# Bias presets on VectorE for three of four chunks, distances on GpSimd, features added inside the loop, fold in column halves

### What does this kernel compute?

```python
def _gated_mlp(x, W1, b1, W2, b2, G1, g1, G2, g2):
    h = jax.nn.silu(x @ W1 + b1)
    h = jax.nn.silu(h @ W2 + b2)
    g = jax.nn.silu(x @ G1 + g1)
    g = jax.nn.sigmoid(g @ G2 + g2)
    return h * g
...
messages = _gated_mlp(bond_features, W1, b1, W2, b2, G1, g1, G2, g2)   # 400000 edges x 64
summed = jax.ops.segment_sum(messages, recv, num_segments=12500)      # recv is sorted
...
x = _layernorm(x + (x + summed), axis=-1)                              # 12500 nodes x 64
```

### Which lines change?

Bias: three of four chunks get the preset by VectorE's copy (chunks 0, 1 and 2 of a trip), and only the fourth keeps the bias matmuls. The distances `rel` are made by GpSimd, as integers; their indices are loaded trip by trip. The node features no longer wait in SBUF to be centred by VectorE: GpSimd multiplies a block of 128 nodes by 4 and adds it to the sums inside the loop. At the end the fold is cut into two column halves, ScalarE squares and copies out of PSUM, and VectorE normalizes every second group itself. At the start VectorE clamps only the first trip's bases, and GpSimd clamps the window starts.

```diff
+PRESETS = 3
...
         def norm(eng, f, source, normed):
...
-            def preset(biased):
-
-                dve.tensor_copy(p_second[0][:, :, :, :], bias_two[:, :, :].rearrange("p k (o d) -> p k o d", o=1)
+            def preset(s, biased):
+
+                dve.tensor_copy(p_second[s % 2][:, :, :, :], bias_two[:, :, :].rearrange("p k (o d) -> p k o d", o=1)
                                 .broadcast_to([P, 2, 2 * TILES, D])).then_inc(biased, 1)
...
                 if exists(c) and s % 2 == 1:
                     gated(c, s)
-                if s % 2 == 0 and exists(c) and exists(c + 2):
-                    preset(biased)
-                if s == 3 and exists(c + 1):
-                    if isinstance(j, int) and j == 0:
-                        dve.wait_ge(dst_t_in[1], 16)
-                    relative(j + 1)
+                if (s + 2) % BODY < PRESETS and exists(c) and exists(c + 2):
+                    preset(s, biased)
                 if exists(c + 1):
-                    if s == 3 or isinstance(j, int) and c == -1:
-                        dve.wait_ge(rel_ready, j + 1 + (s + 1) // BODY)
+                    if isinstance(j, int) and c == -1:
+                        dve.wait_ge(first_rel_ready, 1)
+                    if s == 3:
+                        dve.wait_ge(rel_ready, j + 1)
                     hot(s + 1, rel[:, bass.ds(c + 1, 1), :], onehot_ready)
                 if exists(c) and s == 0:
                     rel_extremes(j)
+                if isinstance(j, int) and c == 1:
+                    bases(slice(BODY, CHUNKS))
...
-                if not isinstance(j, int) or j > 0:
-                    if s == 2:
-                        centre_sum(j)
-                    if s == 3:
-                        centre(j)
...
# GpSimd
+            def add_nodes(b):
+
+                pool.wait_ge(x_t_in, b * 16 + 16)
+                pool.tensor_tensor(x_t[:, :], x_t[:, :], fours[:, :].broadcast_to([D, P]), ALU.mult).then_inc(x_scaled, 1)
+                cols = bass.ds(b * P, P)
+                pool.wait_ge(x_scaled, b + 1)
+                pool.wait_ge(sums_added, b * (2 * BODY) + 4)
+                pool.tensor_tensor(sums[0:D, cols], sums[0:D, cols], x_t[:, :], ALU.add).then_inc(x_added, 1)
+
+            def relative(j):
+
+                chunks = bass.ds(j * BODY, BODY)
+                pool.wait_ge(dst_t_in, j * 16 + 16)
+                pool.tensor_tensor(rel[:, chunks, :], dst_t[:, chunks, :],
+                                   base[:, chunks].rearrange("p (c o) -> p c o", o=1).broadcast_to([P, BODY, 2 * TILES]),
+                                   ALU.subtract).then_inc(rel_ready, 1)
...
+                if s == 1 and not (isinstance(b, int) and b == BLOCKS - 1):
+                    if isinstance(b, int) and b == 0:
+                        pool.wait_ge(base_ready, 2)
+                    relative(b + 1)
+                if s == 1:
+                    add_nodes(b)
...
# TensorE
-                for o in range(2 if s % 2 else 0):
+                for o in range(2 if s % BODY >= PRESETS else 0):
                     rows = slice(D * o, D * o + D)
                     for m in range(2):
                         pe.matmul(p_second[s % 2][D * m:D * m + D, o, :, :], bias_ones[rows, :],
...
-                    if s % 2 == 0:
-                        pe.wait_ge(biased, j * (BODY // 2) + (s // 2 + 2))
+                    if (s + 2) % BODY < PRESETS:
+                        pe.wait_ge(biased, presets(j, s + 2))
                     pe.wait_ge(gate_ready, c + 1)
                     second(s + 2, second_done)
...
+                        for o in range(2):
+                            nodes = slice(n * P + o * D, n * P + (o + 1) * D)
+                            last = pe.matmul(folded(f)[o * D:(o + 1) * D, b * D:(b + 1) * D], sums[:, nodes], fold[:, :],
+                                             start=True, stop=True, skip_group_check=True)
+                    last.then_inc(fold_done, 1)
...
# ScalarE, at the end
-                    act.wait_ge(y_ready, f + 1)
+                    act.wait_ge(fold_done, f + 1)
...
+                    act.activation(sq[f % 2][:, :, :].rearrange("p b d -> p (b d)"), folded(f), ACT.Square, scale=0.125)\
                        .then_inc(squared, 1)
+                    if not is_direct(f):
+                        act.activation(y[:, f * FINAL:(f + 1) * FINAL, :].rearrange("p b d -> p (b d)"), folded(f), ACT.Copy)\
+                           .then_inc(y_copied, 1)
```

More of the change, by code:

```diff
@@ L30 @@
 FINALS = BLOCKS // FINAL
-FOLD = D + D // 2
+DIRECT = 2
 EPS = 1e-5
@@ L82, in build @@
         iota = sb("iota", [P, WINDOW])
-        fold = sb("fold", [P, FOLD])
+        fold = sb("fold", [P, D])
         x_in = [sb(f"x_in{s}", [P, HALF]) for s in range(SLOTS)]
@@ L107, in build @@
         sums = sb("sums", [P, SUM_COLS])
-        x_n = sb("x_n", [P, BLOCKS, D])
-        x_sum = sb("x_sum", [P, BLOCKS])
+        x_t = sb("x_t", [D, P])
+        fours = sb("fours", [D, 1])
+        y = sb("y", [P, BLOCKS, D])
         sq = [sb(f"sq{s}", [P, FINAL, D]) for s in range(2)]
-        stat = sb("stat", [P, 4, BLOCKS])
+        stat = sb("stat", [P, 3, BLOCKS])
+        eps = sb("eps", [P, 1])
         warm = sb("warm", [1, 1])
@@ L116, in build @@
         p_second = [ps(f"p_second{s}", [P, 2, 2 * TILES, D]) for s in range(2)]
[L118 removed]
+        w1_in, w2_in, b1_in = sem("w1_in"), sem("w2_in"), sem("b1_in")
         x_loaded = [sem(f"x_loaded{s}") for s in range(SLOTS)]
[L120 to L122 removed]
+        dst_t_in = sem("dst_t_in")
+        firsts_in, starts_in, base_ready, starts_ready = sem("firsts_in"), sem("starts_in"), sem("base_ready"), sem("starts_ready")
+        fours_ready, x_t_in, x_scaled, x_added = sem("fours_ready"), sem("x_t_in"), sem("x_scaled"), sem("x_added")
+        eps_ready = sem("eps_ready")
         iota_ready, consts = sem("iota_ready"), sem("consts")
@@ L141, in build, with is_direct, directs, copies @@
         swept = sem("swept")
-        fold_done, y_ready = sem("fold_done"), sem("y_ready")
-        squared, summed, var_ready, std_ready = sem("squared"), sem("summed"), sem("var_ready"), sem("std_ready")
-        rstd_ready, normed, last_normed = sem("rstd_ready"), sem("normed"), sem("last_normed")
+        fold_done, y_copied = sem("fold_done"), sem("y_copied")
+        squared, summed, std_ready, rstd_ready = sem("squared"), sem("summed"), sem("std_ready"), sem("rstd_ready")
+        normed, direct_normed = sem("normed"), sem("direct_normed")
         stored = sem("stored")
         def folded(f):
-            return p_second[f // 2 % 2][:, f % 2, :, :].rearrange("p t d -> p (t d)")
-        def sweep(eng, chunk_work, sems, before=None, after=None, settle=None):
+            banks = [p[:, o, :, :].rearrange("p t d -> p (t d)") for p in p_second for o in range(2)]
+            banks += [p[:, o, :] for p in p_first for o in range(2)]
+            return banks[f % 8][:, 0:FINAL * D]
+        def is_direct(f):
+            return f % DIRECT == 1
+        def directs(f):
+            return sum(is_direct(g) for g in range(f + 1))
+        def copies(f):
+            return f + 1 - directs(f)
+        def sweep(eng, chunk_work, sems, before=None, after=None, settle=None, finish=None):
             eng.wait_ge(most_ready, 1)
             most = eng.value_load(most_outside[0:1, 0:1])
-            with eng.If(most > 0):
+            def work():
                 if before:
@@ L171, in sweep, with norm @@
                     after()
-        def norm(eng, f, normed):
+            if finish:
+                with eng.If(most < 1):
+                    finish()
+                with eng.Else():
+                    work()
+                    finish()
+            else:
+                with eng.If(most > 0):
+                    work()
+        def norm(eng, f, source, normed):
             cols = slice(f * FINAL, (f + 1) * FINAL)
-            eng.wait_ge(rstd_ready, f + 1)
-            eng.tensor_tensor(x_n[:, cols, :], x_n[:, cols, :],
-                              stat[:, 3, cols].rearrange("p (b o) -> p b o", o=1).broadcast_to([P, FINAL, D]),
+            eng.tensor_tensor(y[:, cols, :], source,
+                              stat[:, 2, cols].rearrange("p (b o) -> p b o", o=1).broadcast_to([P, FINAL, D]),
                               ALU.mult).then_inc(normed, 1)
@@ L186, in load_x, with load_dst_t, load_nodes @@
                   .then_inc(x_loaded[s], 16)
[L188 to L194, removed]
+            def load_dst_t(j):
+                part = bass.ds(j * BODY, BODY)
+                sp.dma_start(dst_t[:, part, :], dst_tiles[:, part, :]).then_inc(dst_t_in, 16)
+            def load_nodes(b):
+                sp.dma_start(x_t[:, :], x_nodes[:, bass.ds(b, 1), :].rearrange("d a n -> d (a n)")).then_inc(x_t_in, 16)
             load_x(0, 0)
+            load_x(0, 1)
+            load_dst_t(0)
             for h in range(2):
@@ L200, in _ @@
```

(166 more changed lines are left out.)

53 lines of the change are left out of this document (24 added, 29 removed).

### Where does the old version spend its time?

The page is one execution under the profiler, slowest core; times in us unless marked ns, Lnnn a source line. Parts: engine busy times, 40 slices in busy tenths (PEclk is TensorE's granted clock), DMA queues, the critical chain, the costliest instruction groups (busy, mean ns, idle before and its releaser), DMA issues.

```text
span 995.0 us, 98251 instructions
## 1 busy us (share of the span) xinstructions
PE 973.7 (98%) x41763; PEld 754.2 (76%) x41765; DVE 864.8 (87%) x1928; ACT 833.6 (84%) x1208; POOL 294.9 (30%) x823
## 2 busy tenths in 40 slices
PE   7999999999999999999999999999999999999977
PEld 4677777777777777777777777777777777777767
DVE  6789888888988889889898898888888889888858
ACT  5788888888888888888888888888888888888844
POOL 5222232222322222222222222232222322322224
PEclk9999999999999999999999999999999999999989
DMA  6533343333333434433334343343333333333303
GB/s 218 185 111 110 106 114 106 109 113 105 112 110 107 114 106 108 113 106 114 106 107 114 106 111 110 106 114 107 109 112 105 112 109 108 114 105 110 112 2 130
DMA packets 60671, 111.40 MB, mean 112 GB/s; under 512 B 7281, under 2 KB 9457, under 8 KB 60530
## 3 DMA queue, kind: packets, MB, share of 16 engines
q1 hardware_dynamic: 59922, 111.02, 38.8%
q10 hardware_dynamic: 736, 0.20, 0.1%
HBM read 107.98 MB, written 3.21 MB: 112 GB/s over the span
## 4 chain that ended last, share of the span: by engine, by line
PE 97%; DVE 1%; issue 1%; DMA 0%; ACTq 0%; ACT 0%; DVEq 0%
PE p_second L595 37%; PE p_first L576 35%; PE p_first L607 18%; PE p_second L587 4%; PE p_second L688 2%; DMA bias_two<-b_second 0%; DVE base L453 0%; DVE p_second L374 0%; PE p_first L554 0%; ACTq L307 0%; DVE x_n L176 0%; DVE stat L530 0%; DVE msg L369 0%; DVE stat L532 0%; DVE x_n L525 0%
## 5 line engine op out<-in xcount | busy, mean ns | idle before, releaser
L281 POOL TENSOR_TENSOR sums<-sums,staged 128x48 f32 x784 | 271.7, 347 | 676.1 <-DVE staged L400 609.1
L595 PE MATMUL p_second<-w2g,hidden 64*64 64x64 f32 x25088 | 451.7, 219 | 5.6 <-issue 4.8
L595 PEld LDWEIGHTS p_second<-w2g,hidden 64*64 64x64 f32 x25088 | 439.8, 135 | 11.5 <-issue 4.9
L317 ACT ACTIVATE hidden<-p_first,b1g 128x1024 f32<-128x1024 f32 x392 | 438.8, 1119 | 3.4 <-PE p_first L576 3.3
L607 PEld LDWEIGHTS p_first<-onehot,msg 64*64 64x64 f32 x12544 | 268.8, 134 | 207.9 <-issue 192.7
L576 PE MATMUL p_first<-x_in,w1g 64*64 64x512 f32 x3136 | 424.1, 599 | 1.0 <-DMA x_in<-x_edges 0.9
L321 ACT ACTIVATE silu<-p_second 128x512 f32<-128x512 f32 x392 | 234.1, 597 | 128.2 <-PE p_second L595 103.2
L369 DVE SCALAR_TENSOR_TENSOR msg<-gate,silu 128x512 f32<-128x512 f32 x392 | 271.3, 692 | 71.4 <-ACT gate L322 64.6
L607 PE MATMUL p_first<-onehot,msg 64*64 64x48 f32 x12544 | 260.1, 217 | 2.4 <-DVE msg L369 2.1
L362 DVE TENSOR_TENSOR onehot<-iota,rel 128x384 f32<-128x384 f32 x392 | 234.2, 597 | 14.5 <-DVE rel L434 2.3
L374 DVE COPY p_second<-bias_two 128x1024 f32<-128x1024 f32 x196 | 238.6, 1217 | 2.5 <-DMA bias_two<-b_second 2.5
(11 more groups left out here) (48 smaller groups left out, 106.1 us busy)
## 6 DMA issues: line engine op xcount, KB each, us to landing
x_in<-x_edges SPq DMA_DIRECT2D x392, 256.0 KB, 2.7
x_n<-x_nodes SPq DMA_DIRECT2D x7, 448.0 KB, 4.7
out<-x_n SPq DMA_DIRECT2D x14, 224.0 KB, 1.9
dst_t<-dst_tiles SPq DMA_DIRECT2D x1, 1552.0 KB, 7.7
dst_first<-dst_firsts SPq DMA_DIRECT2D x2, 98.0 KB
w1g<-w_first ACTq DMA_DIRECT2D x1, 64.0 KB, 3.6
bias_two<-b_second ACTq DMA_DIRECT2D x1, 64.0 KB, 4.8
bias_in<-b_second ACTq DMA_DIRECT2D x2, 16.0 KB, 3.3
```

Source lines behind the costliest of these rows:

```text
L281: pool.tensor_tensor(sums[:, bass.ds(at[h], WINDOW)], sums[:, bass.ds(at[h], WINDOW)], staged[s % 2][:, h, :], ALU.add).then_inc(sums_adde ...
L317: act.activation(hidden[s % 2][:, :, :], p_first[s % 2][:, :, :], ACT.Silu, bias=b1g1[:, 0:1])\
L595: last = pe.matmul(p_second[s % 2][D * h:D * h + D, o, t, :], hidden[s % 2][rows, h, edges], w2g2[rows, :], start=False, stop=True, skip_g ...
```

### How long did it take before?

| | before |
|---|---|
| measured runs, us | 997.38 median of 3 (994.78 to 999.64) |
| profiled execution, us | 996.54, span 995.0 |
| PE, DVE, ACT, POOL busy | 98%, 87%, 84%, 30% |
| chain that ended last | PE 97%, DVE 1%, issue 1% |
| on it: second layer, first layer, scatter | 37%, 35%, 18% |
| on it: bias matmuls (L587), fold (L688) | 4%, 2% |
| 500 to 600 us: PE, DVE, ACT, POOL busy | 100.00, 88.84, 87.19, 29.12 us |
| 965 to 995 us: PE, DVE, ACT, POOL busy | 23.12, 21.42, 12.06, 12.20 us |
| granted TensorE clock, 500 to 600 us | 1.00 |

### What did the forecast say?

The prediction took TensorE to bound the kernel before, and the loop to be closed through VectorE after: 997 + 25 (loop) - 10 (start and end) = 1012 us, range 980 to 1028.

### Faster or slower?

Change in run time: +2.5%.

The changed kernel took 1022.03 us, median of 4 runs (1021.13 to 1022.38), against 997.3 us before: ratio 1.0247, 95% interval 1.0221 to 1.0273. It is slower by 25 us, in the forecast range and on the forecast side.

The account below looks back on a forecast made before the run.

Parts of the forecast that it names:

- the forecast side: Whole kernel: slower, with a chance of 0.72, against 0.20 for faster and 0.08 for no change.
- TensorE as the bound of the loop: Loop before the change: the chain of waits is almost wholly TensorE's work, with an odd chunk's bias matmuls on it, 0.22 us.
- the bias matmuls of one chunk would be saved and not gained: Fourth step: TensorE comes to the first layer earlier by its saved 0.22 us and only waits longer for VectorE's copy.
- the message after the preset comes 0.27 to 0.41 us later: Fourth chunk of a trip: preset and one-hot take 1.59 to 1.73 us where VectorE's rows took 1.32, delaying message and copy.
- these rows left no gap before the change: Fourth chunk, VectorE: distances, one-hot and centring fill 507.85 to 509.17, 1.32 us, without a gap.
- the first layer that waits for the copy about 0.1 us to spare: End of the fourth step: TensorE's first layer could take about 0.1 us of delay in VectorE's copy of the sums.
- the trip at 0.26 us more: Loop closed through VectorE: 0.26 us more in each of 97 trips, 25 us.
- The ends: Kernel's start and end: 2 us less for clamp against preset, 8 us less for the fold in column halves; 10 together.
- ScalarE was expected to pace the end: Fold: column halves could halve its 23.57 us on TensorE, but ScalarE's squares, copies and roots set the pace; 8 us less.
- The strongest way to the other side: Second chunk's idle time absorbs VectorE's later message, TensorE stays the bound: 997 - 21 - 10, about 966 us; faster had 0.20.

### Why was the prediction right, and where its terms were off?

The main cause: the third preset stands on VectorE's way in the fourth step of a trip. In this step VectorE makes the fourth chunk's message, then the preset, a one-hot, the next message and the copy of the fourth chunk's sums, and TensorE's next first layer waits for that copy. With the preset there, message follows message after 2.20 us in place of 1.93, TensorE's way through the step (from the second layer behind the third chunk's scatter to that first layer) takes 3.96 us in place of 3.48, and a trip 10.03 us in place of 9.58. With this preset alone undone, the changed kernel fell from 1022.0 to 987.2 us; with it cut to half its length, to 977.5 us; and added alone to the kernel before, it took that from 996.4 to 1069.4 us.

- The prediction started from TensorE as the bound of the loop. In this step that was not so even before the change. The first layer at its end started 1.01 us after the second layer ahead of it (509.16 to 510.17), where the same matmuls in the second chunk's step needed 0.93 (504.43 to 505.36), so TensorE already waited some 0.08 us for the copy of the sums. That copy stands behind a message, and the message stood behind ScalarE's gate: it started 0.70 us after the gate, as it did with the third preset undone, where the trace marks that wait. The step was closed by ScalarE's gate before, and is closed by VectorE's rows now.
- That the bias matmuls of one chunk would be saved and not gained was right. They cost 0.22 us a time, but the step without them had to wait for VectorE in two places. PE's busy time from 500 to 600 us fell from 100.00 to 96.65 us while the kernel got slower.
- That the message after the preset comes 0.27 to 0.41 us later was right: it starts 2.87 us after the second layer at the head of the step (504.38 to 507.25), against 2.48 before (506.69 to 509.17). Of the 0.39 us, 0.27 are the preset in place of the distances and the centring (2.20 us from message to message, against 1.93), the lower end of what was forecast, and 0.12 are a later start of the message ahead of it (0.67 us after that second layer, against 0.55), which was not foreseen. The reading that these rows left no gap before the change was off: with the preset added alone, the way grew by 0.78 us where the preset takes 1.13, so the rows before had been stretched by 0.35 us: the message stood behind ScalarE's gate, and the distances and the one-hot took 0.28 and 0.67 us where they took 0.18 and 0.56 there.
- The prediction gave the first layer that waits for the copy about 0.1 us to spare and put the trip at 0.26 us more; the trip grew by 0.44. That term was mis-sized, 25 us for what measured 43 (96 trips of 0.444). There was nothing to spare: before the change that first layer already came 0.39 us after the start of the copy of the sums, as it did after. So the whole 0.39 us came through, and a further 0.09: one of GpSimd's additions made the message behind the preset longer by that much; with the features left out of the loop, the kernel got 7.4 us faster. Of the sum, 0.48, some 0.03 us came back in the rest of the trip.
- The ends were mis-sized the other way, 10 us for some 18. From the last trip's reduction to the end the time fell from 42.6 to 28.2 us, 14.4 less, where 8 had been estimated; the start and the first trips give the other 4 (43 - 14.4 - 24.3, the difference of the spans). Of the 14.4 us, 11.7 are the fold itself (23.76 us from its first start to its last end, 12.05 now) and 3.4 the way to it; 0.7 are lost behind it. Part of this was TensorE's clock, of which the prediction said nothing: before the change it was granted at 0.50 (1.2 GHz) from 961.2 to 967.9 us, TensorE having stood idle since 958.3, and the fold's matmuls came 0.21 us apart in that stretch and 0.11 behind it; after the change the clock stayed at 1.00 there. An estimate from these rows, and from the four matmuls ahead of the fold (1.68 us before, 0.96 now), is 2.5 us. ScalarE was expected to pace the end, and VectorE does, with two groups of the layernorm in 1.9 us. The two errors, 18 us too little in the loop and 8 too little off the ends, partly cancelled, so that the forecast of 1012 us came within 10 us is in part luck.
- The strongest way to the other side, in which VectorE's idle time in the second chunk would absorb the preset, did not come about. That idle time is a wait for ScalarE's gate in front of a message (64.6 us in all before, 63.6 after). When VectorE comes to it, TensorE has been held up already and the gate is late with it. Nor could it have brought the 966 us given for it. With the third preset undone VectorE stood idle for 0.38 us until ScalarE's gate, and the message still came 2.47 us after the second layer, where before the change it came after 2.48: ScalarE sets a floor there. And with half the preset, where half of that chunk's bias matmuls are gone, the trip is 9.57 us against 9.58 before.

Rivals: GpSimd's new work is a part of the cause, 7.4 us with the features, and not the main one. That it is a VectorE preset in that step at all, whatever its length, falls with the halved one. What stays open is why the message ahead of the preset starts 0.12 us later. It follows the copy of the third chunk's sums, which starts 0.95 us after its scatter matmuls (503.93 to 504.88), against 0.82 before (506.24 to 507.06). The features are not the reason, nor is the third preset: that message started 0.67 to 0.68 us after the second layer in all four kernels in which VectorE no longer makes the distances and the centring, with the third preset undone or halved and with the features left out, and 0.56 with the third preset added alone to the kernel before. So it came with those rows leaving VectorE, among them a reduction just ahead of that copy; which of them, no run isolated.

### What carries over to other kernels?

Before work is moved from the busiest engine to another, the second engine's way is to be read row by row in the step where the work lands: from what starts it to what the first engine waits for. Here TensorE's matmuls and the way through ScalarE and VectorE were within 0.1 us of each other in that step. Saving 0.22 us of matmuls and lengthening the other way, from 3.48 to 3.96 us, was a loss, although VectorE was busy for only 87% of the time before. With half of the moved piece that step stayed at 3.48 us, and a loss of 25 us became a gain of 19. That gain came from the rest of the change, at the start and the end of the kernel, and not from the loop, whose trip was then 9.57 us against 9.58.

### What did the runs show of the hardware?

- PE's busy share can't tell a bound engine from one that waits a little in every trip. From 500 to 600 us it is 100.00 us both before the change and with the third preset undone, though the trips are 9.58 and 9.66 us, and the chain of waits gave PE 97% in both. The wait showed only in the distance between the starts of the same groups of matmuls, before the change 1.01 us in one step and 0.93 in another. The Trainium skill, in "Trainium Kernel Development and Optimization", section "Performance Expectations", calls matmul busy time a bad metric for how close a kernel is to roofline, because matmuls are pipelined. These rows fit that, though they show a hidden wait and not a distance to roofline.
- In the rows compared here, the later of two overlapping operations of GpSimd and VectorE grew longer, and the one that started first did not, unless it was itself behind another. A GpSimd addition of 128x48 took 0.66 us when it started 0.03 us behind a VectorE one-hot, 0.50 us when it started inside a message (507.57 and 507.24 before the change, the message keeping its 0.69 us), and 0.28 undisturbed. A message that started while an addition ran took 0.78 us in the changed kernel and 0.80 with the third preset undone, in place of 0.69; one that started 0.08 us before an addition's end, with the third preset halved, kept its 0.69.
